# Expert 0's second layer as split products in the second mixture, and shorter gate arithmetic

**Profile.** One profiled execution on the slowest core, in us unless ns is written; L12 is line 12 of the kernel. 1 busy time (PEld: TensorE's weight loads), 2 busy tenths in 40 slices (PEclk: granted clock), 3 DMA queues, 4 the chain that ended last, 5 costly groups with the idle time before them and its releaser, 6 DMA issues.

```text
span 101.3 us, 1988 instructions; the slowest of 8 cores (100.8 to 101.3 us)
## 1 busy us (share of the span) xinstructions
PE 93.7 (93%) x700; PEld 87.9 (87%) x700; DVE 74.9 (74%) x267; ACT 65.6 (65%) x143; POOL 7.4 (7%) x19
## 2 busy tenths in 40 slices
PE   5999999999999999899999999999999979888680
PEld 5997999999899998889987999999999968756470
DVE  5535778869596689737875897788899886883872
ACT  5155938745745691867628798777777648957660
POOL 1000000045000000019600000000000000000000
PEclk9999999999999999999999999999999999999999
DMA  2999999990000000000000000084000000000001
GB/s 63 201 261 298 327 319 312 336 341 32 0 3 6 0 0 0 0 0 6 0 0 0 3 0 0 15 180 177 0 0 0 6 0 0 0 0 0 0 3 52
DMA packets 2473, 7.45 MB, mean 74 GB/s; under 512 B 280, under 2 KB 800, under 8 KB 2336
## 3 DMA queue, kind: packets, MB, share of 16 engines
q1 hardware_dynamic: 2464, 7.33, 24.0%
HBM read 7.19 MB, written 0.14 MB: 72 GB/s over the span
## 4 chain that ended last, share of the span: by engine, by line
PE 84%; DVE 9%; ACT 3%; issue 2%; DVEq 0%
PE y L1028 16%; PE z L963 8%; PE z L965 7%; PE z L964 7%; PE y L950 5%; PE y L955 4%; PE z L971 4%; PE y L963 2%; PE y L964 2%; PE y L965 2%; DVE xh L536 2%; PE y L1122 2%; PE z L1057 1%; PE SA L986 1%; PE z L1190 1%
## 5 line engine op out<-in xcount | busy, mean ns | idle before, releaser
L396 ACT ACTIVATE hidden<-z,early_params 128x256 f32<-128x256 f32 x72 | 30.0, 471 | 14.6 <-PE z L965 13.5
L963 PE MATMUL z<-xT_hi,w_hi 128*128 128x256 f32 x64 | 19.3, 301 | 0.0
L965 PE MATMUL z<-xT_hi,w_lo 128*128 128x256 f32 x64 | 18.0, 281 | 0.0
L964 PE MATMUL z<-xT_lo,w_hi 128*128 128x256 f32 x64 | 18.0, 281 | 0.0
L1028 PE MATMUL y<-w_raw,hidden 128*128 128x128 f32 x144 | 17.5, 276 | 0.0
L1028 PEld LDWEIGHTS y<-w_raw,hidden 128*128 128x128 f32 x144 | 16.8, 192 | 0.2
L963 PEld LDWEIGHTS z<-xT_hi,w_hi 128*128 128x128 f32 x64 | 12.1, 189 | 0.3 <-issue 0.2
L964 PEld LDWEIGHTS z<-xT_lo,w_hi 128*128 128x128 f32 x64 | 12.1, 189 | 0.1
L965 PEld LDWEIGHTS z<-xT_hi,w_lo 128*128 128x128 f32 x64 | 12.1, 188 | 0.0
L719 DVE TENSOR_TENSOR h_lo<-hidden,h_hi 128x512 fp32r<-128x512 f32 x14 | 9.6, 689 | 2.0 <-ACT h_hi L424 1.8
L658 DVE SCALAR_TENSOR_TENSOR x_res<-y,half_gates,x_res 128x128 f32<-128x128 f32 x18 | 5.5, 345 | 3.3 <-PE y L1028 3.2
(11 more groups left out here) (239 smaller groups left out, 188.8 us busy)
## 6 DMA issues: line engine op xcount, KB each, us to landing
w_raw<-w SPq DMA_DIRECT2D x8, 512.0 KB, 10.8
side_params<-side SPq DMA_DIRECT2D x1, 1221.0 KB, 15.1
w_raw<-w SPq DMA_DIRECT2D x2, 256.0 KB, 4.5
w_bc<-w_rows SPq DMA_DIRECT2D x1, 512.0 KB, 5.3
w_bc<-w_rows SPq DMA_DIRECT2D x1, 384.0 KB, 5.9
early_params<-early SPq DMA_DIRECT2D x1, 171.0 KB, 2.7
x_res<-x SPq DMA_DIRECT2D x1, 128.0 KB, 2.4
out<-x_res SPq DMA_DIRECT2D x2, 64.0 KB, 1.5
```

Source lines behind the costliest of these rows:

```text
L396: last = act.activation(h_of(q, i + n2), z[j % Z_BANKS][:, n2 * TOK:(n2 + 1) * TOK], ACT.Silu, bias=bias1(q, i + n2))
L963: pe.matmul(dst, hi, m_hi, start=start, stop=False)
L964: pe.matmul(dst, hi, m_lo, start=False, stop=False)
L965: return pe.matmul(dst, lo, m_hi, start=False, stop=stop)
```

**Old kernel.**

- time before, median of 3: 103.12 us (103.08 to 103.39)
- profiled execution, time: 103.06 us
- its span on the slowest core: 101.3 us
- TensorE matmul busy: 93.7 us (93%)
- VectorE busy: 74.9 us (74%)
- ScalarE busy: 65.6 us (65%)
- chain that ended last: PE 84%, DVE 9%, ACT 3%, issue 2%
- granted TensorE clock: 1.0 of full speed on seven cores, 0.996 on one

**Reference program.**

```python
def _L0_ffn_ref(x, Wr1, br1, Wr2, br2, Ws1, bs1, Ws2, bs2, We1, be1, We2, be2):
    xf = x.reshape(-1, Cc)
    logits = jax.nn.relu(xf @ Wr1 + br1) @ Wr2 + br2
    gates = jax.nn.softmax(logits, axis=-1)
    tg, ti = jax.lax.top_k(gates, K)            # K = 2 of E = 8
    tg = jax.nn.softmax(tg / K, axis=-1)
    out = jax.nn.silu(xf @ Ws1 + bs1) @ Ws2 + bs2
    for e in range(E):
        h = jax.nn.silu(xf @ We1[e] + be1[e]) @ We2[e] + be2[e]
        w = jnp.sum(tg * (ti == e), axis=-1)
        out = out + w[:, None] * h
    return out.reshape(Bb, Tt, Cc)

x = x + 0.5 * _L0_ffn_ref(_layernorm(x), ...)
x = x + _L0_attn_ref(_layernorm(x), ...)        # state space
x = x + 0.5 * _L0_ffn_ref(_layernorm(x), ...)
x = x + 0.5 * _L1_ffn_ref(_layernorm(x), ...)   # channel mixing
x = x + _L1_attn_ref(_layernorm(x), ...)        # splats
x = x + 0.5 * _L1_ffn_ref(_layernorm(x), ...)
```

**Patch.** In the second mixture the second layer of expert 0 becomes split products, so its two pairs of hidden values are split as well, and its weights are split in the first mixture: one more high part on ScalarE, each one pair earlier, and one more remainder on VectorE. The logits are sorted straight from PSUM and the shift is applied to the sorted eight, so the softmax comes out in sorted order and its two largest values are read by position. The two gate weights come from the sum and the difference of the two picks; the gates are held at twice their value, with factors 0.25 where 0.5 stood. In the second mixture the sorting stands ahead of all splits, and the softmax behind the splits of pairs 0 and 1.

```diff
--- before.py
+++ after.py
@@ -50,7 +50,7 @@
 FIRST_SPLITS = [2, 3, 4, 5, 6, 7, 8, 0, 1]
 
 
-SECOND_SPLITS = list(range(1, LAST))
+SECOND_SPLITS = list(range(LAST))
 
 
 def is_split(j):
@@ -159,16 +159,14 @@
         weighted = [sb(f"weighted{n}", [P, TOK]) for n in range(2)]
         w_bc = sb("w_bc", [P, E - 1, TOK])
         r1 = sb("r1", [RH + 1, TOK])
-        lg_max, lg, lg_top = sb("lg_max", [P, TILES]), sb("lg", [P, TILES, E]), sb("lg_top", [P, TILES, 8])
-        th, ex_num, ex_den, ex_rden = (sb(n, [P, TILES, E]) for n in ("th", "ex_num", "ex_den", "ex_rden"))
+        lg, lg_top = sb("lg", [P, TILES, E]), sb("lg_top", [P, TILES, E])
+        th, ex_den, ex_rden = (sb(n, [P, TILES, E]) for n in ("th", "ex_den", "ex_rden"))
         ex, ex_sum, ex_rec = sb("ex", [P, TILES, E]), sb("ex_sum", [P, TILES]), sb("ex_rec", [P, TILES])
-        ex_top = sb("ex_top", [P, TILES, 8])
         top_at, top_atf = sb("top_at", [P, TILES, 8], U32), sb("top_atf", [P, TILES, 2])
         diff0, diff, th_diff = sb("diff0", [P, TILES]), sb("diff", [P, TILES]), sb("th_diff", [P, TILES])
-        tw = sb("tw", [P, TILES, 2])
         expert_no_i, expert_no = sb("expert_no_i", [P, E], I32), sb("expert_no", [P, E])
         pick = [sb(f"pick{n}", [P, TILES, E]) for n in range(2)]
-        pickw = [sb(f"pickw{n}", [P, TILES, E]) for n in range(2)]
+        pick_sum, pick_diff = sb("pick_sum", [P, TILES, E]), sb("pick_diff", [P, TILES, E])
         gates, half_gates, wT = sb("gates", [P, TILES, Q]), sb("half_gates", [P, TILES, Q]), sb("wT", [Q, TOK])
         w_rows = nc.dram_tensor("w_rows", [E, TOK], F32)
 
@@ -230,8 +228,8 @@
         tail_sd, tail_rstd = sem("tail_sd"), sem("tail_rstd")
 
         xT_copied, xT_hi_made, xT_split = sem("xT_copied"), sem("xT_hi_made"), sem("xT_split")
-        router_mm, router_relu, logits_mm, logits_read = (
-            sem(n) for n in ("router_mm", "router_relu", "logits_mm", "logits_read"))
+        router_mm, router_relu, logits_mm, gate_shift, logits_read = (
+            sem(n) for n in ("router_mm", "router_relu", "logits_mm", "gate_shift", "logits_read"))
         gate_step, gate_tanh, gate_diff, gate_w, gate_half = (
             sem(n) for n in ("gate_step", "gate_tanh", "gate_diff", "gate_w", "gate_half"))
         wT_mm, wT_read, w_stored = sem("wT_mm"), sem("wT_read"), sem("w_stored")
@@ -383,7 +381,7 @@
                 act.preload_act_table_set(SILU)
 
             def gate_tanh_logits(f):
-                act.wait_ge(logits_read, f + 1)
+                act.wait_ge(gate_shift, f + 1)
                 act.activation(th[:, :, :], lg[:, :, :], ACT.Tanh, scale=0.5).then_inc(gate_tanh, 1)
 
             def gate_tanh_diff(f):
@@ -562,30 +560,24 @@
                 dve.tensor_scalar(r1[0:RH, :], SA[0:RH, 0:TOK], ep("br1", RH), 0.0, ALU.add, ALU.max)\
                     .then_inc(router_relu, 1)
 
-            GATE = 17
-
-            def gate_logits(f):
+            GATE = 12
+
+            def gate_top(f):
+
+                g = GATE * f
                 dve.wait_ge(logits_mm, f + 1)
-                logits = SF[:, 0:TILES * E].rearrange("p (t e) -> p t e", e=E)
-                dve.tensor_reduce(lg_max[:, :], logits, AX.X, ALU.max).then_inc(gate_step, 1)
-                dve.wait_ge(gate_step, GATE * f + 1)
-                dve.tensor_tensor(lg[:, :, :], logits, lg_max[:, :].unsqueeze(2).to_broadcast([P, TILES, E]),
-                                  ALU.subtract).then_inc(logits_read, 1)
-
-            def gate_top(f):
-
-                g = GATE * f
+                for t in range(TILES):
+                    last = dve.max(lg_top[:, t, :], SF[:, t * E:(t + 1) * E])
+                last.then_inc(gate_step, 1)
+                dve.wait_ge(gate_step, g + 1)
+                dve.tensor_tensor(lg[:, :, :], lg_top[:, :, :], lg_top[:, :, 0:1].to_broadcast([P, TILES, E]),
+                                  ALU.subtract).then_inc(gate_shift, 1)
+                for t in range(TILES):
+                    last = dve.max_index(top_at[:, t, :], lg_top[:, t, :], SF[:, t * E:(t + 1) * E])
+                last.then_inc(logits_read, 1)
                 dve.wait_ge(logits_read, f + 1)
-                for t in range(TILES):
-                    last = dve.max(lg_top[:, t, :], lg[:, t, :])
-                last.then_inc(gate_step, 1)
+                dve.tensor_copy(top_atf[:, :, :], top_at[:, :, 0:2]).then_inc(gate_step, 1)
                 dve.wait_ge(gate_step, g + 2)
-                for t in range(TILES):
-                    last = dve.max_index(top_at[:, t, :], lg_top[:, t, :], lg[:, t, :])
-                last.then_inc(gate_step, 1)
-                dve.wait_ge(gate_step, g + 3)
-                dve.tensor_copy(top_atf[:, :, :], top_at[:, :, 0:2]).then_inc(gate_step, 1)
-                dve.wait_ge(gate_step, g + 4)
                 for n in range(2):
                     dve.tensor_tensor(pick[n][:, :, :], expert_no[:, :].unsqueeze(1).to_broadcast([P, TILES, E]),
                                       top_atf[:, :, n:n + 1].to_broadcast([P, TILES, E]), ALU.is_equal)\
@@ -595,38 +587,33 @@
 
                 g = GATE * f
                 dve.wait_ge(gate_tanh, 2 * f + 1)
-                dve.tensor_scalar(ex_num[:, :, :], th[:, :, :], 1.0, None, ALU.add).then_inc(gate_step, 1)
                 dve.tensor_scalar(ex_den[:, :, :], th[:, :, :], -1.0, 1.0, ALU.mult, ALU.add).then_inc(gate_step, 1)
-                dve.wait_ge(gate_step, g + 8)
+                dve.wait_ge(gate_step, g + 4)
+                dve.tensor_tensor(pick_sum[:, :, :], pick[0][:, :, :], pick[1][:, :, :], ALU.add).then_inc(gate_step, 1)
+                dve.wait_ge(gate_step, g + 5)
                 dve.reciprocal(ex_rden[:, :, :], ex_den[:, :, :]).then_inc(gate_step, 1)
+                dve.tensor_tensor(pick_diff[:, :, :], pick[0][:, :, :], pick[1][:, :, :], ALU.subtract)\
+                    .then_inc(gate_step, 1)
+                dve.wait_ge(gate_step, g + 7)
+                dve.scalar_tensor_tensor(ex[:, :, :], th[:, :, :], 1.0, ex_rden[:, :, :], ALU.add, ALU.mult)\
+                    .then_inc(gate_step, 1)
                 dve.wait_ge(gate_step, g + 9)
-                dve.tensor_tensor(ex[:, :, :], ex_num[:, :, :], ex_rden[:, :, :], ALU.mult).then_inc(gate_step, 1)
+                dve.tensor_reduce(ex_sum[:, :], ex[:, :, :], AX.X, ALU.add).then_inc(gate_step, 1)
+                dve.tensor_tensor(diff0[:, :], ex[:, :, 0], ex[:, :, 1], ALU.subtract).then_inc(gate_step, 1)
                 dve.wait_ge(gate_step, g + 10)
-                dve.tensor_reduce(ex_sum[:, :], ex[:, :, :], AX.X, ALU.add).then_inc(gate_step, 1)
-                for t in range(TILES):
-                    last = dve.max(ex_top[:, t, :], ex[:, t, :])
-                last.then_inc(gate_step, 1)
+                dve.reciprocal(ex_rec[:, :], ex_sum[:, :]).then_inc(gate_step, 1)
                 dve.wait_ge(gate_step, g + 12)
-                dve.reciprocal(ex_rec[:, :], ex_sum[:, :]).then_inc(gate_step, 1)
-                dve.tensor_tensor(diff0[:, :], ex_top[:, :, 0], ex_top[:, :, 1], ALU.subtract).then_inc(gate_step, 1)
-                dve.wait_ge(gate_step, g + 14)
                 dve.tensor_tensor(diff[:, :], diff0[:, :], ex_rec[:, :], ALU.mult).then_inc(gate_diff, 1)
 
             def gate_weights(f):
 
-                g = GATE * f
+                dve.wait_ge(gate_step, GATE * f + 8)
                 dve.wait_ge(gate_tanh, 2 * f + 2)
-                for n, sign in enumerate((0.5, -0.5)):
-                    last = dve.tensor_scalar(tw[:, :, n], th_diff[:, :], sign, 0.5, ALU.mult, ALU.add)
-                last.then_inc(gate_step, 1)
-                dve.wait_ge(gate_step, g + 15)
-                for n in range(2):
-                    dve.tensor_tensor(pickw[n][:, :, :], pick[n][:, :, :], tw[:, :, n:n + 1].to_broadcast([P, TILES, E]),
-                                      ALU.mult).then_inc(gate_step, 1)
-                dve.wait_ge(gate_step, g + 17)
-                dve.tensor_tensor(gates[:, :, 1:Q], pickw[0][:, :, :], pickw[1][:, :, :], ALU.add).then_inc(gate_w, 1)
-                dve.wait_ge(gate_w, f + 1)
-                dve.tensor_scalar(half_gates[:, :, :], gates[:, :, :], 0.5, None, ALU.mult).then_inc(gate_half, 1)
+                for t in range(TILES):
+                    dve.scalar_tensor_tensor(gates[:, t, 1:Q], pick_diff[:, t, :], th_diff[:, t:t + 1], pick_sum[:, t, :],
+                                             ALU.mult, ALU.add).then_inc(gate_w, 1)
+                dve.wait_ge(gate_w, TILES * (f + 1))
+                dve.tensor_scalar(half_gates[:, :, :], gates[:, :, :], 0.25, None, ALU.mult).then_inc(gate_half, 1)
 
             def gate_rows(f):
                 dve.wait_ge(wT_mm, f + 1)
@@ -663,7 +650,7 @@
                 dve.wait_ge(f_bias_mm, 1)
                 for t in range(TILES):
                     dve.wait_ge(f_added, TILES * BIAS_BEHIND + t + 1)
```

(52 more changed lines are left out.)

**Estimate beforehand.** TensorE was taken as the limit where the change acts: 103.12 us, less 0.30 saved, plus 0.25 to 0.35 of waits, gave 103.1 us. The forecast was 103.05 us, no measurable change, range 102.70 to 103.45.

**Outcome.** Slower: a run takes 0.56% more time than it did.

| | before | changed |
|---|---|---|
| time, median | 103.14 us (102.92 to 103.39) | 103.78 us (103.11 to 104.30) |
| ratio | | 1.0056, 95% interval 1.0039 to 1.0074 |
| profiled execution, time | 103.06 us | 103.30 us |
| its span on the slowest core | 101.3 us | 101.2 us |
| second mixture, first high part of the turned tokens to TensorE's first product of the last expert, eight cores | 26.51 to 26.53 us | 26.92 to 26.94 us |

The change makes the kernel slower by 0.64 us, and yet the profiled span is no longer than before. Each execution has a time and, from the trace, a span for each core.

The account below looks back on a forecast made before the run.

Parts of the forecast that it names:

- its own sum: Whole kernel: 103.12 - 0.30 + 0.25 to 0.35, 103.1 us; 103.05 taken, as waits may be shorter than added up.
- the strongest rival: VectorE's small operations run 0.3 us longer than counted, delaying the third pair too: 103.5 us; slower by over 0.3%: 0.17.
- The saving on TensorE: Second mixture, expert 0: two plain pairs with first-layer blocks take 3.14 us, split ones 2.84 us; saves 0.30 us.
- The wait at the first pair: Second mixture: VectorE's remainder ready at 57.8 to 57.9, where TensorE stands at 57.52; costs about 0.3 us.
- The third pair: Second mixture: its remainder ready near 60.7, against 60.66 before; later stream starts perhaps 0.1 us earlier or later.
- the first mixture, forecast at no cost: VectorE and ScalarE each get 0.6 to 0.7 us more there; ScalarE waits 9.5 us for TensorE, so nothing counted.

**Why the prediction was wrong.**

The prediction said 103.05 us, no measurable change, in a range of 102.70 to 103.45; measured were 103.78 us, 0.56% slower. (The forecast also stood just under its own sum, which gives 103.07 to 103.17 us.)

**The main cause of the loss.** The part of the time that lies outside the recorded instructions became longer and uneven, and it did so with the ten more TensorE instructions of the change. The time minus the largest span was 1.74 to 1.87 us in 45 executions of the kernel before, on three chips, and 1.77 to 2.91 us with the change, on average 2.26 against 1.81 us: 0.45 of the 0.56 us by which the mean time rose. Taking five warm-up products, whose results nothing uses, out of the changed kernel, and so ten instructions (1470 to 1460), brought it back to 1.77 to 1.86 us and the time to 103.25 us, a ratio of 1.0013 (0.9997 to 1.0028) to the kernel before. Putting five such products into the kernel before, with three idle ScalarE instructions and no other work, raised it to 2.03 to 3.15 us and the time to 104.52 us. The gate arithmetic with its semaphore left it at 1.76 to 1.84 us, three idle ScalarE instructions alone at 1.77 to 1.87 us.

**The step that failed.** The sum began with the time before, 103.12 us, and added what moves on the path inside the trace. That takes the 1.8 us between time and span for a constant. It rose by 0.45 us on average, more than any other term moved the time, and it stood in no row of the page. Neither did the strongest rival name it: that had a longer chain of small operations on VectorE, a late third pair and 103.5 us. The third pair did come late, but not through those operations, which took 1.16 us ahead of the first split and 1.18 us in the softmax, where 1.3 to 1.4 and 1.2 had been counted.

**The saving on TensorE, 0.30 us for two pairs: right.** Two plain pairs with their first-layer blocks took 3.14 us (57.52 to 60.66). In the changed kernel first pair, block, second pair and block take 57.40 to 60.32, if the last product's start (60.20) and the spacing of 0.12 us are added; that is 2.92 us, 2.84 as forecast and 0.08 us for the slower first product after a wait.

**The wait at the first pair, about 0.3 us: right in size, in part by luck.** From VectorE's first high part of the turned tokens to the second layer's first product the cores took 4.70 to 4.72 us before and 5.02 to 5.05 us changed. The wait itself was foreseen. Its size is two misses that cancel: the chain from the logits to the first remainder's end took 2.3 us, where 2.4 to 2.5 had been summed, and the 0.15 us from the remainder's end to TensorE's start (57.25 to 57.40) were not in the sum.

**The third pair, forecast as late by 0.04 us: too small.** It is 0.3 us late: from the same starting point 7.86 us before (52.80 to 60.66) and 8.17 us changed (52.37 to 60.54). The sum of VectorE's operations left out two things. VectorE waits 0.20 us for ScalarE's high part of the second pair (it starts at 57.46, and the remainder before it ends at 57.25), and TensorE starts 0.15 us after the remainder's end (60.39 to 60.54). A further 0.08 us is lost behind it, in the restart: the third pair to the last expert took 18.67 us before and 18.75 us changed. Added up, 0.32 us of wait at the first pair, less 0.22 us (0.30 less the restart of 0.08), plus 0.22 us of wait at the third pair (60.32 to 60.54) and 0.08 us of restart: the second mixture became 0.4 us longer, where about nothing had been forecast.

**Most of that did not reach the span, and the first mixture, forecast at no cost, was in fact shorter.** Cores at full clock average 101.16 us with the change, where the kernel before had 100.96 to 101.03 us on three chips: 0.15 to 0.2 us. In the profiled executions the time from VectorE's first high part of the turned tokens in the first mixture to the first statistics of the state space block is 33.18 us on average of the eight cores with the change and 33.56 us before; behind it, up to the second mixture, the two kernels differ by no more than 0.01 us. The shorter gate arithmetic is the likely reason: the changed kernel without the five warm-up products has 33.18 us too, while the kernel before with three idle ScalarE instructions added has 33.7 us, with the five warm-up products or without. With the split pairs alone and the old gate arithmetic it was 33.5 to 33.6 us, and there the second mixture was 0.7 us longer, and so was the span. The prediction counted no such gain. How large it is stays uncertain: the cores of the kernel before differ among themselves by 0.6 us in this stretch, and the new gate arithmetic alone (33.32 us) left the average span where it was.

**What stays open.** Why ten instructions matter there isn't shown; the trace holds nothing of that time, and whether it lies ahead of the first recorded instruction or behind the last isn't known. The pages hold one hint, the code that is fetched while the kernel runs, the same five transfers on queue 8 before, after and in every kernel that was built from the two:

```profile
q8 instruction: 5, 0.08, 0.3%
```

The Trainium skill's page "Runtime: NRT & Kernel Launch", section "Instruction fetch mechanics", says that an engine's instructions come in blocks of 256 or 16 KiB, which the sequencer fetches one ahead; five transfers of 0.08 MB in all agree with 16 KiB each. By that page 1460 instructions end 180 into the sixth block and 1470 end 190 into it; an estimate from the page alone would be that the code behind the kernel then crosses a block boundary at another place. No run here shows that boundary or a fetch at it. Against a pure count speaks that ten idle waits in one place near the end, also 1470, gave only 1.76 to 1.99 us. Whether it takes products and not waits, another place, or ScalarE's three instructions on top of the ten (every kernel with more than 2.0 us has both) was not tried. Nor was the changed kernel run on the chip of the two kernels that decide here, the changed one with five warm-up products fewer and the one before with five more; run a second time, on another chip, it showed the surplus again, 1.82 to 2.82 us.

**What to carry to other kernels.**

Keep the time less the largest span beside every comparison, for all executions and not the profiled one alone: where it spreads, the loss is not in the timeline, and rows can't explain it. Then try the program's length by itself, with idle instructions added or warm-up work left out; here leaving out ten instructions of 1470 was worth 0.5 us (103.78 to 103.25). And when products are split whose operands another engine must prepare, put the engines' waits for one another and the restart into the sum, not the operations alone.

**What the runs showed of the hardware.**

- Time outside the recorded instructions isn't fixed: 1.74 to 1.87 us in 45 executions of the kernel before, and 2.03 to 3.15 us with ten TensorE and three ScalarE instructions more and no other work. It behaves so at a full granted clock and near 0.84 alike: the split pairs alone gave 1.76 to 3.32 us on the chips with the lower one.
- A TensorE product after a wait holds the engine 0.20 us, in a stream 0.12 us (128x256, fp32r), and the first one started 0.15 us after the end of the VectorE operation that it waited for (57.25 to 57.40 and 60.39 to 60.54 us).
